# Attention scores and weights on row halves or on all 128 rows of TensorE, in a fused transformer layer

**Trace summary.** One profiled execution on the slowest core, in us unless ns is written; L12 is line 12 of the kernel. 1 busy time (PEld: TensorE's weight loads), 2 busy tenths in 40 slices (PEclk: granted clock), 3 DMA queues, 4 the chain that ended last, 5 costly groups with the idle time before them and its releaser, 6 DMA issues.

```text
span 722.5 us, 11639 instructions
## 1 busy us (share of the span) xinstructions
PE 670.5 (93%) x3988; PEld 490.1 (68%) x3988; DVE 502.5 (70%) x870; ACT 324.6 (45%) x544; POOL 457.6 (63%) x399
## 2 busy tenths in 40 slices
PE   6868888989799999999999999999999999999995
PEld 3524455445366777777776777788788878788885
DVE  4775666547577876778787875667865576867775
ACT  2313344435354545554564555544534444544432
POOL 2311111145156678687587979668989988898872
PEclk9968999969799999999999999999999999999999
DMA  3885555552245526252723324344443445454530
GB/s 120 223 231 132 152 137 145 141 147 46 49 136 136 154 77 179 83 154 78 190 90 123 111 75 147 113 122 165 145 127 125 140 137 169 133 188 149 163 98 29
DMA packets 78158, 94.98 MB, mean 131 GB/s; under 512 B 8692, under 2 KB 51188, under 8 KB 78100
## 3 DMA queue, kind: packets, MB, share of 16 engines
q1 hardware_dynamic: 64576, 86.96, 42.0%
q10 hardware_dynamic: 13524, 7.28, 3.5%
HBM read 78.94 MB, written 14.94 MB: 130 GB/s over the span
## 4 chain that ended last, share of the span: by engine, by line
PE 71%; DVE 9%; POOL 8%; issue 6%; ACT 2%; DMA 2%; SPq 1%; ACTq 0%; DVEq 0%; POOLq 0%
PE GU L1047 31%; PE AC L1079 15%; PE AC L879 6%; PE OB L986 5%; PE SW L971 4%; POOL qkTl L463 3%; DVE negmax L725 2%; PE SW L944 2%; PE SIDE L879 2%; POOL w13l L454 2%; PE GU L944 1%; PE SIDE L873 1%; PE SIDE L909 1%; DMA ks<-qk_dram 1%; PE GU L919 1%
## 5 line engine op out<-in xcount | busy, mean ns | idle before, releaser
L463 POOL TENSOR_TENSOR qkTl<-rope_cos,qkTh 128x512 fp32r<-128x512 f32 x96 | 131.1, 1365 | 75.6 <-ACT qkTh L597 75.4
L1047 PE MATMUL GU<-xh,w13h 128*128 128x512 f32 x384 | 159.7, 416 | 4.0 <-DVE rope_cos L796 2.8
L1047 PE MATMUL GU<-xl,w13h 128*128 128x512 f32 x384 | 151.6, 395 | 0.0
L1047 PE MATMUL GU<-xh,w13l 128*128 128x512 f32 x384 | 151.4, 394 | 0.0
L454 POOL TENSOR_TENSOR w13l<-w13f,w13h 128x768 fp32r<-128x768 f32 x64 | 127.1, 1986 | 18.5 <-ACT w13h L582 18.5
L536 ACT ACTIVATE probs<-SW 128x1024 f32<-128x1024 f32 x80 | 82.1, 1026 | 116.5 <-PE SW L971 114.4
L800 DVE TENSOR_TENSOR rope_cos<-rope_cos,wqkv_sb 128x512 f32<-128x512 f32 x96 | 122.6, 1277 | 3.3
L591 ACT ACTIVATE rope_cos<-GU 128x512 f32<-128x512 f32 x96 | 57.4, 598 | 146.9 <-PE GU L1047 138.7
L796 DVE SCALAR_TENSOR_TENSOR rope_cos<-rope_cos,GU 128x512 f32<-128x512 f32 x96 | 65.4, 682 | 49.2 <-ACT rope_cos L591 49.2
L1047 PEld LDWEIGHTS GU<-xh,w13h 128*128 128x128 f32 x384 | 72.4, 189 | 23.6 <-DVE rope_cos L796 4.8
L1047 PEld LDWEIGHTS GU<-xh,w13l 128*128 128x128 f32 x384 | 72.2, 188 | 17.1
(11 more groups left out here) (122 smaller groups left out, 974.8 us busy)
## 6 DMA issues: line engine op xcount, KB each, us to landing
w13f<-w SPq DMA_DIRECT2D x64, 384.0 KB, 3.3
w2f<-w SPq DMA_DIRECT2D x32, 384.0 KB, 3.5
wqkv_sb<-gT_dram SPq DMA_DIRECT2D x64, 192.0 KB, 3.3
wqkv_sb<-gT_dram SPq DMA_DIRECT2D x64, 128.0 KB, 3.5
qk_dram<-qkTh ACTq DMA_DIRECT2D x48, 128.0 KB, 2.8
qs<-qk_dram SPq DMA_DIRECT2D x30, 192.0 KB, 3.7
ks<-qk_dram SPq DMA_DIRECT2D x30, 192.0 KB, 4.6
qk_dram<-qkTl SPq DMA_DIRECT2D x32, 128.0 KB, 3.2
```

What stands on the lines that cost most here:

```text
L463: nc.gpsimd.tensor_tensor(hidl[:, s % 2], hid[:, s % 2], f32(hidh[:, s % 2]), ALU.subtract).then_inc(hidl_ready, 1)
L1047: last = nc.tensor.matmul(GU[:, part], w[:, r % 2, kc, (2 * j + part) * P:(2 * j + part + 1) * P], xx[:, kc, t0:t0 + SEQ], start=(kc == 0 ...
```

**Starting point.**

- time, median of 3 runs: 722.52 us (722.35 to 724.78)
- the profiled execution: 724.26 us, its span 722.5 us
- TensorE (PE) busy: 670.5 us, 93%
- VectorE (DVE) busy: 502.5 us, 70%
- GpSimd (POOL) busy: 457.6 us, 63%
- ScalarE (ACT) busy: 324.6 us, 45%
- chain of waits that ended last: PE 71%, DVE 9%, POOL 8%, issue 6%
- scores (L986 is weights times v) in that chain: OB L986 5%, SW L971 4%, SW L944 2%, GU L944 1%

**Reference program.**

```python
x = x + layernorm(attention(layernorm(x)))     # 16 heads of 16, rope, causal mask, output product Wo
x = x + layernorm(moe(layernorm(x)))           # 32 experts of width 96, the top 8 for each token
# attention
q, k, v = split(x @ Wqkv); q, k = rope(q), rope(k)
scores = einsum('bhqd,bhkd->bhqk', q, k) / sqrt(16), masked to the past
o = softmax(scores) @ v
# moe
h = silu(x @ w1[e]) * (x @ v1[e]);  out += gate[e] * (h @ w2[e])
```

**Patch.**

`ks` gets a stack of its own for each head of a pair, with zeros in the rows where the other head lies. A matmul of scores or weights then takes all 128 rows of `qs` and of one head's `ks`. So all rows that hold no data must hold zeros: the stacks are cleared once at the start (slots 0, 2 and 3 by GpSimd, slot 1 by VectorE), and the rows of maxima in `qs` are cleared by two small DMAs ahead of each later load, from the zero rows of `ks`. The rows of ones are written from another tile, by four DMAs in place of two. To make room, several small tiles (`gates`, `gT_sb`, `attnT`, `y_sb`, `x2T_tile`, `logits`, `chosen`, `picked`) come to lie in tiles that are no longer used by then.

```diff
-        ks = sb("ks", [P, SLOTS_STACK, 2, SEQ], F32R)
+        ks = sb("ks", [P, SLOTS_STACK, 2, 2, SEQ], F32R)
...
+            def clear_maxima(G):
+                if G >= SLOTS_STACK:
+                    for par in range(2):
+                        row, other = 64 * par + TERMS, 64 * (1 - par)
+                        sp.dma_start(f32(qs[row:row + 2, G % SLOTS_STACK]), f32(ks[other:other + 2, G % SLOTS_STACK, :, par])
+                                     ).then_inc(s_load[G % SLOTS_STACK], 16)
+
             def load_stacks(G):
...
+                if G < SLOTS_STACK:
+                    sp.wait_ge(s_blank[G], 3)
                 alone(sp)
+                clear_maxima(G)
...
-                    for which, stack in enumerate((qs, ks)):
+                    for which in range(2):
                         for par in range(2):
+                            stack = ks[:, :, :, par] if which else qs
...
+            def blank(k, part):
+                if part == 0:
+                    nc.gpsimd.memset(f32(qs[:, k]), 0.0).then_inc(s_blank[k], 1)
+                else:
+                    nc.gpsimd.memset(f32(ks[:, k, part - 1]), 0.0).then_inc(s_blank[k], 1)
+
+            for part in range(3):
+                blank(0, part)
             pool.wait_ge(s_prep, 1)
...
                     project(t, step)
+                    if step == 2 and t < 6:
+                        blank(2 + t // 3, t % 3)
...
+            def place_ones(first):
+                act.wait_ge(s_rows, 1)
+                for k in (first, first + 1):
+                    act.wait_ge(s_blank[k], 3)
+                alone(act)
+                for par in range(2):
+                    row = 64 * par + TERMS
+                    nc.scalar.dma_start(f32(ks[row:row + 2, first:first + 2, :, par]).rearrange("p k h t -> p (k h) t"),
+                                        f32(xh[0:2, 0, 0:SEQ]).unsqueeze(1).broadcast_to([2, 4, SEQ])
+                                        ).then_inc(s_krows[first // 2], 16)
+
+            place_ones(0)
...
+                if H == -16:
+                    place_ones(2)
...
+            nc.vector.memset(f32(qs[:, 1]), 0.0).then_inc(s_blank[1], 1)
+            for h in range(2):
+                nc.vector.memset(f32(ks[:, 1, h]), 0.0).then_inc(s_blank[1], 1)
...
                 if w == 0:
-                    pe.wait_ge(s_load[k], 64 * (G // SLOTS_STACK + 1))
+                    pe.wait_ge(s_krows[k // 2], 32)
+                    pe.wait_ge(s_load[k], 64 + 96 * (G // SLOTS_STACK))
...
-                        rows, L = slice(64 * par, 64 * par + TERMS), P * (r + 1)
-                        last = nc.tensor.matmul(S[:, par, col:col + L], qs[rows, k, h, r * P:(r + 1) * P],
-                                                ks[rows, k, h, 0:L], start=(n >= EARLY and e == 0), stop=True, skip_group_check=True)
+                        L = P * (r + 1)
+                        last = nc.tensor.matmul(S[:, par, col:col + L], qs[:, k, h, r * P:(r + 1) * P],
+                                                ks[:, k, h, par, 0:L], start=(n >= EARLY and e == 0), stop=True, skip_group_check=True)
...
-                        rows, j, N = slice(64 * par, 64 * par + ROWS), QT - 1 - r, P * (r + 1)
-                        last = nc.tensor.matmul(SW[:, par, col:col + N], ks[rows, k, h, j * P:(j + 1) * P],
-                                                qs[rows, k, h, j * P:], start=(n >= POOLED and e == 0), stop=True, skip_group_check=True)
+                        j, N = QT - 1 - r, P * (r + 1)
+                        last = nc.tensor.matmul(SW[:, par, col:col + N], ks[:, k, h, par, j * P:(j + 1) * P],
+                                                qs[:, k, h, j * P:], start=(n >= POOLED and e == 0), stop=True, skip_group_check=True)
```

More of the change, by code:

```diff
@@ L105, in build @@
         xl = sb("xl", [P, KC, 2 * SEQ], F32R)
-        gates = sb("gates", [P, 2, QT, EXPERTS])
         half = sb("half", [P, QT])
-        gT_sb = sb("gT_sb", [P, P])
         wqkv_sb = sb("wqkv_sb", [P, KC, 3 * EMB])
@@ L140, in build @@
         attn = sb("attn", [P, 2, QT, HEADS, HD])
+        spare = vs[:, 0].rearrange("p i h v -> p (i h v)")
+        y_sb = spare[:, 0:2 * EMB].rearrange("p (r e) -> p r e", r=2)
+        attnT = spare[:, 2 * EMB:3 * EMB].rearrange("p (c n) -> p c n", c=KC)
+        x2T_tile = spare[:, 3 * EMB:4 * EMB].rearrange("p (c n) -> p c n", c=KC)
+        xn2 = y_sb
+        gT_sb = xn[:, 0, 0:P]
+        logits, chosen, picked = [xn[:, (i + 1) // 2, (i + 1) % 2 * P:((i + 1) % 2 + 1) * P].rearrange("p (t e) -> p t e", t=QT)
+                                  for i in range(3)]
+        gates = rope_sb[:].rearrange("p t a w d -> p (t a w d)").rearrange("p (r t e) -> p r t e", r=2, t=QT)
         wo_sb = sb("wo_sb", [P, KC, EMB])
         wg_sb = sb("wg_sb", [P, KC, EXPERTS])
-        attnT = sb("attnT", [P, KC, P])
-        y_sb = sb("y_sb", [P, 2, EMB])
-        xn2 = y_sb
         post_stat = sb("post_stat", [P, 2, 6])
@@ L151, in build @@
         post_rstd = sb("post_rstd", [P, 2])
-        x2T_tile = sb("x2T_tile", [P, KC, P])
-        logits = sb("logits", [P, QT, EXPERTS])
         top = sb("top", [P, QT, TOPK])
-        chosen = sb("chosen", [P, QT, EXPERTS])
-        picked = sb("picked", [P, QT, EXPERTS])
         gsum = sb("gsum", [P, QT])
@@ L204, in build @@
         s_prep = sem("s_prep")
-        s_ones = sem("s_ones"); s_rows = sem("s_rows"); s_krows = sem("s_krows")
+        s_ones = sem("s_ones"); s_rows = sem("s_rows"); s_blank = [sem(f"s_blank{k}") for k in range(SLOTS_STACK)]; s_krows = [sem(f"s_krows{i}") for i in range(2)]
         ln1_bn = sem("ln1_bn"); ln1_mean = sem("ln1_mean"); ln1_eps = sem("ln1_eps")
@@ L499, in _ @@
             act.wait_ge(s_prep, 1)
-            nc.scalar.activation(qkTh[0:2, 1], half[0:2, 0:1].unsqueeze(2).broadcast_to([2, 4, P]),
+            nc.scalar.activation(xh[0:2, 0, 0:SEQ], half[0:2, 0:1].broadcast_to([2, SEQ]),
                                  ACTF.Identity, bias=1.0, scale=0.0).then_inc(s_rows, 1)
[L502 to L506, removed]
+            def place_ones(first):
[9 more added lines that the diff above has]
+            place_ones(0)
             def project(t, step):
@@ L519, in project @@
                     wait(act, s_spill_high[t % 2], 64 * (t // 2))
-                    if t == 1:
-                        act.wait_ge(s_krows, 32)
                     nc.scalar.copy(qkTh[:, t % 2], qkT_bank(t).rearrange("p (w n) -> p w n", w=4)).then_inc(qkTh_ready, 1)
@@ L558, in close @@
                     xn2T = SIDE[:, 0:EMB].rearrange("p (c n) -> p c n", c=KC)
+                    if T == 0:
+                        for ones in s_krows:
+                            act.wait_ge(ones, 32)
                     nc.scalar.copy(xh[:, :, T % 8 * P:(T % 8 + 1) * P], xn2T).then_inc(xh_ready, 1)
@@ L959, in weigh @@
                 if n == 0:
-                    pe.wait_ge(s_krows, 32)
                     pe.wait_ge(qkTl_ready, BEFORE_W)
```

**Forecast.** TensorE was taken as the bound in the second stage, and as waiting for VectorE's maxima before it. The terms 722.5 - 10 (late) - 5 (first stage) + 2 (start) gave about 709.5 us, between 701 and 718.

**Outcome.** The edit saved 1.6% of the run time.

The changed kernel takes 712.17 us (median of 4 runs, 711.84 to 712.60) against 723.65 us (also 4 runs; the table of the kernel before has the first 3): a ratio of 0.9843, with a 95% interval of 0.9823 to 0.9863. The profiled execution took 712.20 us, its span is 710.5 us.

What follows compares the result with a forecast made beforehand.

Steps and rivals of the forecast that it cites:

- Late stage: Second stage, about 200 to 470 us: 81 visits for scores and weights at 0.12 us each give 10 us on the path.
- 0.12 us net: Late-stage visits: 0.2 us of steps between full array and row halves goes; net of full-row cost, 0.12 us is saved.
- somewhat more: Full-row matmuls: pieces of 128 columns cost above about 0.02 us each, as they hide less of the next weight load.
- First stage: Before 195 us: 79 visits save some 9 us of TensorE time; half counted, 5 us, since TensorE waits for VectorE's maxima.
- one behind the other: Late-stage scores: the two 50-row halves of 512 columns do not run side by side; each takes 0.215 us.
- The cost drawn from it: Scores and weights: all 128 rows cost about 0.02 us more a matmul, from 0.233 us full-row against 0.215 us.
- The start: Kernel start: cleared stacks, ones rows and zero rows on VectorE, GpSimd and the DMA queues cost 1 to 2 us.

**Why the time fell where it did, and what the prediction had wrong.**

**The main cause** is TensorE's clock, which stays up in the first stage. In this stage, until about 195 us, TensorE works between waits, most of them for VectorE's maxima, and with scores and weights on row halves its clock fell from 2.4 to 1.2 GHz about once in every group of waves (granted clock 0.86 between 60 and 195 us). With all 128 rows in use it mostly stays up (0.96 in the same stretch). Read from both traces, matmuls that ran at 1.2 GHz before and at 2.4 GHz after take 13.3 us less; some that came to lie in the remaining low stretches take 1.6 us more; those at full clock in both gain nothing. With full rows in this stage alone the kernel took 713.87 us, with full rows in the late stage alone 721.12 us, with halves throughout on the changed kernel's stacks 725.68 us. The Trainium skill, "TensorE: Matmul & The Clock Gate", section "What's actually happening", says that the clock is set by how busy TensorE has been recently. The busy time that the profile counts does not show it here: 18.06 of 20 us before at a clock of 0.91, and 17.99 of 20 us after at 1.00. So busy time alone does not decide here; what the change alters in these stretches is the rows that scores and weights use.

**The total** was forecast as 709.5 us, between 701 and 718, and came to 712.17. It came out right in part by luck: the late stage was put 6.6 us too high and the first stage 5.5 us too low, and the two errors nearly cancelled.

**Late stage: forecast 10 us, measured 3.4.** A visit is one wave's matmuls of scores, or of weights, between the experts' products. The forecast was 81 visits at 0.12 us net, for the steps between full rows and row halves that go, taken from one visit with two products of 512 columns. That visit does fall from 1.09 to 0.93 us, and visits with pieces of 256 columns do so too. But two waves in five end with two pieces of 128 columns, and their visits gain little. Such a visit in the kernel before, and then in the kernel after:

```profile
407.15 0.40 PE L1047 MATMUL GU<-xh,w13l 128*128 128x512 f32 x1
407.48 0.50 PE L971 MATMUL SW<-qs,ks 50*128 50x384 f32 x4
407.90 0.50 PE L1047 MATMUL GU<-xh,w13h 128*128 128x512 f32 x1
408.24 0.40 PE L1047 MATMUL GU<-xl,w13h 128*128 128x512 f32 x1
```

```profile
396.38 0.40 PE L1085 MATMUL GU<-xh,w13l 128*128 128x512 f32 x1
396.61 0.69 PE L1009 MATMUL SW<-qs,ks 128*128 128x384 f32 x4
397.14 0.45 PE L1085 MATMUL GU<-xh,w13h 128*128 128x512 f32 x1
397.42 0.39 PE L1085 MATMUL GU<-xl,w13h 128*128 128x512 f32 x1
```

It takes 1.04 us instead of 1.09, a gain of 0.05 us: from the first piece to the product behind the four pass 0.53 us where it was 0.42, which eats most of what the steps give. A reading that fits is that pieces so short do not hide the next weight load, which takes 0.19 us on full rows; no run tests it. The six visits that pair such pieces with the product of weights and v ahead of them take 0.14 us longer than before. Over the 78 visits after 200 us (80 after 195 us, one fewer than forecast) the sum is 4.6 us, about 0.06 each, half of the assumed 0.12, with some 1.1 us of longer waits for the maxima among them. About 1.2 us of the 4.6 went into longer waits of TensorE elsewhere, ahead of the gates and of the products of weights and v: it is busy 96.64 of 100 us between 300 and 400 us, where it was 98.43. The prediction did say that pieces of 128 columns would cost "somewhat more", and did not price them.

**First stage: forecast 5 us, measured 10.5.** The step that failed was that half of the 79 visits' savings on those steps would reach the end. At full clock these visits save next to nothing: one with pieces of 384 and 128 columns takes 0.75 us from its mask product to the next one in both kernels, 0.17 us less in the step from the mask into the scores and 0.17 us more in the scores. The gain is the clock, which the prediction read as 0.91 and used only as a sign that TensorE was not the bound. It had no term for a clock that rises.

**The halves run side by side.** The prediction held that the two row halves of a head pair run one behind the other. The trace starts them 3 to 4 ns apart and gives each about 500 ns for 512 columns, where a full-row product has 395. So they run together at about half the pace, and the pair takes 0.43 us, against 0.47 us for two full-row products. The cost drawn from it, 0.02 us a matmul, was right for pieces of 512 columns: the full-row pair takes 0.45 us in the trace of the kernel after.

**The start: forecast 1 to 2 us.** On the changed kernel's stacks, but with scores and weights on row halves, the kernel took 725.68 us against 723.74, a ratio between 0.9997 and 1.0034: in line with it, and not told from zero. In its trace and in that of the changed kernel the first matmul starts 0.7 us later.

**What stays open** is why the clock stays up. Halves that use all their 64 rows instead of 48 or 50 held it in two groups of waves and lost it in others (720.18 us); halves of 48 and 50 rows with every mask product made twice held it from 80 to 140 us (722.31 us), and there the waits were shorter, too. Both changes matter; how they add up, and what the added products do by filling waits alone, was not measured.

**What to carry to other kernels.**

Where TensorE waits in every round and its clock falls, the clock is a term of its own: find the stretches at 1.2 GHz, and ask of a change how many rows its matmuls will use in them and how much other work lies beside, not only how long they take. Price a change of matmul shape by each of the shapes that occur, the short ones above all, and not by the one visit that is easiest to read. When a total comes out right, check it stage by stage: here 10 + 5 was forecast and 3.4 + 10.5 measured.

**What was not expected of the hardware.**

- Row halves in fp32r gave next to no speed: two halves of 512 columns take 0.43 us together, two full-row products 0.47 us, a factor of 1.1. The Trainium skill, "TensorEngine Tiling (Array Packing)", section "Key Properties", says that tiles run in parallel and that a change of tiling mode drains TensorE. The first agrees with starts 3 to 4 ns apart, the second with steps of 0.32 and 0.34 us where 0.23 is usual; the speedup of up to 2 that its section "Theoretical Speedup" gives for at most 64 rows was not seen.
- Added work made a kernel faster: 160 more mask products beside scores and weights on row halves moved the ratio to the kernel before from 1.0016 to 0.9973; the clock held from 80 to 140 us, where it fell three times without them.
- Two matmuls of 8 columns on row halves ahead of each pair of masks, beside full-row scores and weights, cost 8.9 us in 80 visits, about 0.11 us each. Of this 3.9 us were lost by 60 us, where the clock was 0.60 between 40 and 60 us in place of 0.74; from 61 to 195 us it was 1.00.
